# Moving the set-up of an attention kernel: first statistics and transposes earlier, W1 tilted in period zero, row vectors broadcast by copies

### What is the reference?

```python
qn = layer_norm(Q, ln_q_g, ln_q_b)
q, k, v = heads(qn @ Wq + bq), heads(KV @ Wk + bk), heads(KV @ Wv + bv)    # 16 heads of 16
attn = softmax(q @ k.T / 4)
x1 = Q + (merge(attn @ v) @ Wo + bo)
h = layer_norm(x1, ln_ff_g, ln_ff_b)
x2 = x1 + silu(h @ W1 + b1) @ W2 + b2                                      # W1 is 256 x 1024
q_phi, k_phi = elu(x2), elu(KV)
x3 = x2 + (q_phi @ (k_phi.T @ KV)) / (q_phi @ k_phi.sum(0) + 1e-6)
out = layer_norm(x3, gamma, beta)
```

### What does the change do?

Six things are changed. (1) VectorE takes batch 0's row statistics as its first work, and GpSimd fills `k_stack` after it has made their scale and shift. (2) In period 0 TensorE transposes the normalised x before the key and value projection, and ScalarE makes the high part of it at once; VectorE makes the low part of Wq after that of x. (3) The tilt of W1 moves from period 2 (behind the transposes of x, in banks 2 and 3 of X) to the end of the query projection of period 0 (banks 0 and 1 of S); VectorE's tilting moves to the start of period 1, the splitting of W1 into period 1, and the first scores wait for the tilted W1. (4) Only `bo` (plus bv through Wo) still goes through TensorE, in two pieces in period 1 into bank 2 of X; `b2`, `gamma` and `beta` are copied from DRAM to all 128 partitions by DMA. (5) `b1` is loaded with the other weights, into another tile. (6) The first query copies into `q_stack` are issued by ScalarE, no longer by SyncE behind the key copies.

```diff
-            for i, v in enumerate((bo, b2, gamma, beta)):
-                sp.dma_start(rows[:, i * D:(i + 1) * D], v.rearrange("(a d) -> a d", a=1)).then_inc(dense_small_loaded, 16)
+            sp.dma_start(b1_row, b1.rearrange("(a d) -> a d", a=1)).then_inc(b1_loaded, 16)
+            sp.dma_start(bo_row, bo.rearrange("(a d) -> a d", a=1)).then_inc(dense_small_loaded, 16)
             load_weight(w2_in, W2, w2_loaded)
+            for dst, v in ((b2_all, b2), (gamma_all, gamma), (beta_all, beta)):
+                sp.dma_start(dst[:], v.rearrange("(a d) -> a d", a=1).to_broadcast([P, D])).then_inc(rows_loaded, 16)
...
-                    for copy in (copy_keys, copy_queries) if is_first(f) else (copy_queries, copy_keys):
-                        copy()
+                    if not is_first(f):
+                        copy_queries()
+                    copy_keys()
...
-            def ffn_tilt(f):
-                pe.wait_ge(v_copied, done(f))
-
+            def ffn_tilt():
+                pe.wait_ge(wo_w1_loaded, 16 * 2)
                 pe.wait_ge(b1_loaded, 16)
                 pe.wait_ge(dense_spread, 1)
                 for i in range(2):
                     n = slice(i * BANK, (i + 1) * BANK)
                     for k in range(KD):
-                        nc.tensor.matmul(X[:, 2 + i], ff_tilt_wide[:, k], w1_in[:, k, n], start=(k == 0), stop=False)
-                    last = nc.tensor.matmul(X[:, 2 + i], ff_tilt_row[:], b1_row[:, n], start=False, stop=True)
+                        nc.tensor.matmul(S[:, i], ff_tilt_wide[:, k], w1_in[:, k, n], start=(k == 0), stop=False)
+                    last = nc.tensor.matmul(S[:, i], ff_tilt_row[:], b1_row[:, n], start=False, stop=True)
                 last.then_inc(b1_ps, 1)
 
-            def spread_rows():
-
-                pe.wait_ge(wo_w1_loaded, 16 * 2)
-                pe.wait_ge(dense_small_loaded, DENSE_SMALL_COUNT)
-                pe.wait_ge(dense_spread, 1)
-                for k in range(KD):
-                    nc.tensor.matmul(S[:, 2, 0:D], bv_wide[:, k], wqkvo_in[:, 3, k], start=(k == 0), stop=False)
-                nc.tensor.matmul(S[:, 2, 0:D], ones[0:1, 0:P], rows[:, 0:D], start=False, stop=True)
-                for i, o in ((1, S[:, 2, D:2 * D]), (2, S[:, 3, 0:D]), (3, S[:, 3, D:2 * D])):
-                    last = nc.tensor.matmul(o, ones[0:1, 0:P], rows[:, i * D:(i + 1) * D], start=True, stop=True)
-                last.then_inc(rows_ps, 1)
+            def spread_bo(f, k):
+                if k == 0:
+                    pe.wait_ge(v_copied, done(f))
+                    pe.wait_ge(wo_w1_loaded, 16 * 2)
+                    pe.wait_ge(dense_small_loaded, DENSE_SMALL_COUNT)
+                    pe.wait_ge(dense_spread, 1)
+                nc.tensor.matmul(X[:, 2, 0:D], bv_wide[:, k], wqkvo_in[:, 3, k], start=(k == 0), stop=False)
+                if k == KD - 1:
+                    nc.tensor.matmul(X[:, 2, 0:D], ones[0:1, 0:P], bo_row, start=False, stop=True).then_inc(rows_ps, 1)
...
             def linear_state(b, d, f):
...
-                if is_first(b):
-                    pe.wait_ge(w1_set, 1)
...
                     if is_first(f):
                         query_tilt()
+                        x_columns(f)
                         pe.wait_ge(proj_set, 1)
...
                 if f is not None:
-                    if is_first(f):
-                        x_columns(f)
                     k_columns(f, a, e)
                 up(1, [0])
                 if a is not None:
                     if is_first(a):
-                        pe.wait_ge(dense_set, 1)
+                        pe.wait_ge(w1_set, 1)
                     scores(a, b, e, 0, 0)
                     scores(a, b, e, 0, 1)
                 up(1, [1])
                 if b is not None:
                     project_o(b)
+                if a is not None and is_first(a):
+                    spread_bo(f, 0)
...
-                if b is not None and is_first(b):
-                    ffn_tilt(f)
+                if a is not None and is_first(a):
+                    spread_bo(f, 1)
...
                     project_q(f)
                     if is_first(f):
-                        spread_rows()
+                        ffn_tilt()
...
@@ ScalarE
                     if is_first(f):
                         normalise_x()
+                        x_high()
                         act.wait_ge(wq_set, 1)
                         nc.scalar.copy(wq_hi[:], wq_raw[:]).then_inc(wq_hid, 1)
...
                 if a is not None and is_first(a):
                     w2_high()
+                    w1_high()
...
                     columns_hi(q_hi, 1).then_inc(q_hid, 1)
                     if is_first(f):
+                        act.wait_ge(q_split, done(f))
+                        for part, src in enumerate((q_hi, q_hi, q_lo)):
+                            act.dma_start(q_stack[32 * part:32 * part + 32, f.slot].bitcast(F32), src[:].bitcast(F32)
+                                          ).then_inc(q_stacked, 16)
                         wo_high()
-                if b is not None and is_first(b):
-                    w1_high()
...
@@ VectorE
                     if is_first(f):
                         set_up_query()
                         x_low()
+                        query_low()
                     if a is not None and is_first(a):
-                        dense_rows()
+                        w1_tilted()
...
-                if b is not None and is_first(b):
-                    w1_tilted()
+                if a is not None and is_first(a):
+                    dense_rows()
+                    w1_low()
...
+            dve.wait_ge(x_loaded[0], 16)
+            row_stats(0, xs[:, 0], stat1)
+            mean_variance(0, stat1, mv1, Batch(0, 0))
             dve.wait_ge(gain_loaded, 16 * 2)
...
@@ GpSimd
-            periods(pool, period)
+            def fill_key_rows():
+                pool.wait_ge(fixed_set, FIXED_COUNT)
+                G.memset(k_stack[:].bitcast(F32), 0.0).then_inc(k_fixed, 1)
+                for n, rows_ in enumerate((4, 3, 2, 1)):
...
+            periods(pool, period, fill_key_rows)
```

More of the change, by code:

```diff
@@ L128, in build @@
         wq_raw = hn
-        rows = probs[0:1].rearrange("o h q -> o (h q)")[:, 0:4 * D]
-        b1_row = x3_tiles[0:1, 1:3].rearrange("o i t e -> o (i t e)")
+        bo_row = probs[0:1].rearrange("o h q -> o (h q)")[:, 0:D]
+        b1_row = x1_b2[0:1].rearrange("o s t e -> o (s t e)")
         bq_row = aug[0:1, 0]
@@ L142, in build @@
             sem(n) for n in ("wq_loaded", "wkv_loaded", "small_loaded", "w2_loaded", "dense_small_loaded"))
-        gain_loaded, wo_w1_loaded, b1_loaded = sem("gain_loaded"), sem("wo_w1_loaded"), sem("b1_loaded")
+        gain_loaded, wo_w1_loaded, b1_loaded, rows_loaded = sem("gain_loaded"), sem("wo_w1_loaded"), sem("b1_loaded"), sem("rows_loaded")
         passed, ones_set, wq_ordered, fixed_set, ident_set = (
@@ L182, in build @@
         y_set, yg_set, y_out_set = (sem(n) for n in ("y_set", "yg_set", "y_out_set"))
-        SMALL_COUNT, DENSE_SMALL_COUNT, FIXED_COUNT = 16 * 3, 16 * 7, 3
+        SMALL_COUNT, DENSE_SMALL_COUNT, FIXED_COUNT = 16 * 3, 16 * 4, 3
         block = es.enter_context(nc.Block())
@@ L298, in period @@
                     load_c(g)
-                if a is not None and is_first(a):
-                    sp.wait_ge(proj_set, 1)
-                    sp.dma_start(b1_row, b1.rearrange("(a d) -> a d", a=1)).then_inc(b1_loaded, 16)
                 if a is not None:
@@ L568, in attend @@
                         pe.wait_ge(v_copied, done(f))
+                        if is_first(a):
+                            pe.wait_ge(dense_set, 1)
                 for c in range(4):
@@ L742, in period, with x_high @@
                     columns_hi(qpT_hi, 1).then_inc(qpT_hid, 1)
+                def x_high():
+                    act.wait_ge(xT_ps, done(f))
+                    wait(act, q_ps, number(f))
+                    columns_hi(xT_hi, 1).then_inc(xT_hid, 1)
                 def normalise_x():
@@ L790, in period @@
                 gate(2)
[L791 to L794, removed]
+                if f is not None and not is_first(f):
+                    x_high()
                 hidden_hi(1)
@@ L850, in _ @@
             V.memset(ff_tilt_row[:], 1.0 / D).then_inc(ones_set, 1)
[L851 to L862, removed]
             def set_up_projections():
@@ L883, in set_up_query, with query_low @@
                 last.then_inc(wq_set, 1)
+            def query_low():
                 dve.wait_ge(wq_set, 1)
@@ L910, in w1_tilted @@
                     last = V.scalar_tensor_tensor(out=w1_in[:, k], in0=w1_in[:, k], scalar=cols[:, 5, k:k + 1],
-                                                  in1=X[:, 2:4].rearrange("p b n -> p (b n)"), op0=ALU.mult, op1=ALU.add)
+                                                  in1=S[:, 0:2].rearrange("p b n -> p (b n)"), op0=ALU.mult, op1=ALU.add)
```

(32 more changed lines are left out.)

### What did one profiled run look like?

The page is one execution under the profiler, slowest core; times in us unless marked ns, Lnnn a source line. Parts: engine busy times, 40 slices in busy tenths (PEclk is TensorE's granted clock), DMA queues, the critical chain, the costliest instruction groups (busy, mean ns, idle before and its releaser), DMA issues.

```text
span 928.6 us, 21799 instructions
## 1 busy us (share of the span) xinstructions
PE 893.5 (96%) x7646; PEld 817.6 (88%) x7646; DVE 673.9 (73%) x1546; ACT 578.1 (62%) x1259; POOL 557.6 (60%) x911
## 2 busy tenths in 40 slices
PE   5789999999999999999999999999999999999995
PEld 3558999999999999999999999999999999998885
DVE  5566777777777777777777777777777777777755
ACT  3446667666666766666676666667666666666542
POOL 5223366656666675666667566656765656676556
PEclk9699999999999999999999999999999999999998
DMA  6433344433344443334444433444442244443000
GB/s 184 80 52 58 60 80 80 65 64 61 65 69 81 80 64 69 61 62 68 80 81 69 67 61 59 68 80 82 74 66 61 54 69 80 80 76 53 14 13 34
DMA packets 56249, 63.30 MB, mean 68 GB/s; under 512 B 8006, under 2 KB 43595, under 8 KB 56140
## 3 DMA queue, kind: packets, MB, share of 16 engines
q1 hardware_dynamic: 56140, 61.91, 38.3%
HBM read 15.48 MB, written 8.39 MB: 26 GB/s over the span
## 4 chain that ended last, share of the span: by engine, by line
PE 89%; DVE 4%; ACT 2%; issue 2%; POOL 1%; DMA 1%; SPq 1%; POOLq 0%; DVEq 0%; ACTq 0%
PE X L541 19%; PE X L445 18%; PE X L328 17%; PE S L557 7%; PE X L571 6%; PE S L461 6%; PE S L328 5%; PE X L369 5%; PE S L407 3%; PE S L369 2%; PE X L385 1%; DVE neg_max L953 1%; POOL k_stack L1195 1%; PE S L494 1%; DMA q_stack<-q_lo 1%
## 5 line engine op out<-in xcount | busy, mean ns | idle before, releaser
L1247 POOL TENSOR_TENSOR a_lo<-act_f,a_hi 128x512 fp32r<-128x512 f32 x128 | 163.8, 1293 | 176.3 <-ACT a_hi L701 176.3
L830 ACT ACTIVATE probs_all<-S 120x512 f32<-120x512 f32 x256 | 135.2, 602 | 29.8 <-PE S L557 29.8
L445 PE MATMUL X<-hT_lo,w_hi 128*128 128x256 f32 x512 | 148.2, 289 | 0.0
L707 ACT ACTIVATE late<-X 128x512 f32<-128x512 f32 x128 | 75.8, 592 | 112.7 <-PE X L445 112.7
L541 PE MATMUL X<-w_lo,a_hi 128*128 128x256 f32 x512 | 145.2, 284 | 0.0
L445 PE MATMUL X<-hT_hi,w_lo 128*128 128x256 f32 x512 | 143.0, 279 | 0.0
L445 PE MATMUL X<-hT_hi,w_hi 128*128 128x256 f32 x512 | 142.9, 279 | 0.0
L541 PE MATMUL X<-w_hi,a_hi 128*128 128x256 f32 x512 | 142.4, 278 | 0.0
L541 PE MATMUL X<-w_hi,a_lo 128*128 128x256 f32 x512 | 142.4, 278 | 0.0
L953 DVE TENSOR_REDUCE neg_max<-S 128x8 f32<-128x960 f32 x128 | 141.1, 1145 | 0.3 <-PE S L461 0.3
L961 DVE SCALAR_TENSOR_TENSOR act_f<-late,X 128x512 f32<-128x512 f32 x128 | 87.1, 681 | 36.2 <-ACT late L707 36.0
(11 more groups left out here) (174 smaller groups left out, 2414.1 us busy)
## 6 DMA issues: line engine op xcount, KB each, us to landing
q_stack<-q_hi SPq DMA_DIRECT2D x64, 256.0 KB, 5.1
xs<-in_x_dram SPq DMA_DIRECT2D x32, 256.0 KB, 2.7
q_stack<-q_lo SPq DMA_DIRECT2D x32, 256.0 KB, 7.0
out_dram<-x_tiles SPq DMA_DIRECT2D x31, 256.0 KB, 2.1
k_stack<-k_hi SPq DMA_DIRECT2D x128, 60.0 KB, 4.2
cs<-in_ctx_dram SPq DMA_DIRECT2D x32, 120.0 KB, 2.2
k_stack<-k_lo SPq DMA_DIRECT2D x64, 60.0 KB, 4.0
act_f<-in_L_xattn_W_dram SPq DMA_DIRECT2D x1, 1024.0 KB, 8.3
```

Source lines behind the costliest of these rows:

```text
L445: last = nc.tensor.matmul(o, (w1_hi, w1_lo)[s][:, c, m * P:(m + 1) * P], (hT_hi, hT_lo)[v][:, c], start=(n == 0), stop=(n == len(parts) - 1))
L707: nc.scalar.activation(th[:, u % 2], X[:, 2 + u % 2], ACT.Tanh, scale=0.5).then_inc(th_set, 1)
L830: nc.scalar.activation(probs[:, 2 * p:2 * p + 2], S[0:LK, p % 4].rearrange("k (h q) -> k h q", h=2), ACT.Exp).then_inc(probs_set, 1)
L1247: G.tensor_tensor(a_lo[:, u], act_f[:, u], a_hi[:, u].bitcast(F32), ALU.subtract).then_inc(a_split, 1)
```

### How long did it take before?

| | before |
|---|---|
| time, median of 3 runs | 932.34 us (931.25 to 935.21) |
| profiled execution | 930.4 us, span 928.6 us |
| TensorE (PE) busy | 893.5 us, 96% |
| VectorE / ScalarE / GpSimd busy | 673.9 / 578.1 / 557.6 us |
| mean granted TensorE clock, 0 to 20, 20 to 30, 30 to 40, 40 to 50, 50 to 60 us | 0.93 to 1.00, 0.73, 0.61, 0.70, 1.00 |
| chain that ended last, whole span | PE 89%, DVE 4%, ACT 2%, issue 2% |
| chain that ended last, first 80 us | led by POOL `k_stack` 9.0%, DMA `q_stack<-q_lo` 8.6%, PE L557 8.1% |

### What did the forecast say?

TensorE was taken as the bound, so time won in the first four periods should reach the end: 4.2 + 0.7 = 4.9 us, from 932.3 to 927.4 us. Predicted 927.3 us, range 923.3 to 931.0.

### What happened to the run time?

The edit saved 0.53% of the run time.

The changed kernel takes 927.82 us (median of 13 runs, 926.44 to 929.87); the kernel before took 933.19 us in the 13 runs beside it (931.16 to 935.21). The ratio is 0.9947, 95% interval 0.9936 to 0.9957. Timed once more on another chip it took 928.43 us against 932.14 us, ratio 0.9954 (0.9940 to 0.9968). The profiled execution took 927.86 us with a span of 926.0 us, 2.6 us under the span of before; the table says why that is less than the medians differ.

The account below looks back on a forecast made before the run.

Parts of the forecast that it names:

- 4.2 us from period two: Period two: gain from taking out W1's tilting matmuls and VectorE's work behind them, 3 us plus 1.2 us.
- 0.7 us from periods zero and one: Periods zero and one: net of added tilt, removed row products and earlier start, scores start at about 30 us, 0.7 us earlier.
- the largest term, 3 us: Period two: the transposed scores start about 3 us earlier with the tilt of W1 gone.
- The maxima and the second norm of batch 0: Period two: VectorE and transpose work that must still be made, so not all 10.5 us come back.
- The other 1.2 us: Period two: 1.2 us more gained because ScalarE no longer splits W1 in front of the exponentials.
- the tilt at 7 us with the clock low for part of it: Period zero: six wide matmuls added where four row products of about 4 us stood, taken as 7 us.
- the 10 us named for the slow side: Period zero: tilt wholly at the low clock, with other delays ending at 936 us; chance of slower 0.04.
- The head, 2.5 us earlier at the query projection: Period zero: normalising x moves from 13.74 to about 9 us, so the query projection starts about 2.5 us earlier.
- The first scores, 0.7 us earlier, held by the tilt: Period one: first scores start at about 30 us, 0.7 us earlier, waiting for the tilt with 2.39 us of VectorE.
- Query copies on a second queue: Period zero: query copies leave on a second queue, so the scores' wait for them, to 30.73 us, goes.
- The split of W1 falls into waits.: Period one: ScalarE's and VectorE's split of W1 falls into their waits; no cost was counted.

Follow-up runs that it names:

- the one with fillers: The changed kernel with six more matmuls that do no work of the reference, before period 2's first scores and output projection: 927.67 us, ratio 0.9949.

### Why was the prediction right, and which term of it was not?

The prediction was 927.3 us, 0.54 for a gain of over 0.5%; measured were 927.82 us and a ratio of 0.9947. The sum was 4.2 us from period two and 0.7 us from periods zero and one; the medians differ by 5.4 us in one comparison and 3.7 us in the other. By the means of two profiles of each kernel, 1.1 us came up to the first scores of period two, 2.7 us from there to the attention rows of the next period, and 0.7 us behind them. The gain came where it was expected, but the largest term, 3 us, was 0.6 to 1.3 us: that the total came out so close is partly luck.

**The main cause.** The tilt of W1 (six wide matmuls, 5.97 us) is gone from period two's chain and costs little where it stands now, because the change makes room for it in period zero: the query projection starts 2.7 us earlier (15.43 after 18.09 us), and the four row products that stood behind it, 3.7 us from 20.33 us on, are gone. The second context projection starts at 25.25 us with the tilt in front of it, where it started at 25.37 before. With the tilt put back into period two and all else as changed, TensorE stood idle for 6.14 us at that place, waiting for ScalarE and VectorE, and although nothing filled that time, the transposed scores of period one came only 0.1 us earlier (40.21 instead of 40.34 us). What the move costs behind them is in the part on the split of W1. No part does this alone: the tilt's move by itself, with the row products and the late head kept, took 933.12 us (1.9 thousandths slower than before), the change without the early head 932.67 us (no difference), the change without the tilt's move 930.15 us (2.4 thousandths faster), all together 5 thousandths faster. A kernel with the early head and the row products kept in front of the tilt was not run.

**Period two, 4.2 us: the places were right, the larger term was not.** From its first scores to the attention rows of the next period the kernel before took 22.4 and 23.9 us in two profiles, the changed one 20.2 and 20.7 us: 1.7 to 3.7 us less. Of this the prediction gave 3 us to an earlier start of the transposed scores; counted from the period's first scores, they came 0.6 to 1.3 us earlier (14.2 and 14.7 after 15.5 and 15.3 us). The maxima and the second norm of batch 0 took over as said. What the estimate left out is the clock: with the tilt gone, the output and the query projection ran at the lower clock in both profiles of the changed kernel, 2.94 and 2.83 us in the first, where they had taken 1.69 and 1.63 us. That is 2.4 us more, about what is missing. That this is the reason is likely, not shown. The other 1.2 us, for ScalarE no longer splitting W1 in front of the exponentials, held: the exponentials start 0.6 us after the transposed scores (67.14 after 66.58 us) where it had been 1.4 us (68.94 after 67.54), 0.8 us less, and the wait of 0.96 us for them inside the transposed scores is gone. Against the second profile of the kernel before this stretch gained 2.6 us, most of the rest being probability products at the lower clock there (3.61 against 2.17 us).

**Period zero, the tilt at 7 us with the clock low for part of it.** It took 5.97 us, all at the full clock. Without the early head the same matmuls took 6.5 us in one profile, and with the tilt moved alone 11.5 us in an execution of 942.11 us: the 10 us named for the slow side were real. What decides between them the runs do not show. The Trainium skill, TensorE: Matmul & The Clock Gate, section "What's actually happening", has the clock gate set by how busy TensorE has been recently. The tilt at full speed behind work from 10.96 to 17.6 us with one break of half a microsecond agrees with that; the tilt at half speed behind 8 us of unbroken work does not fit it without more.

**The head, 2.5 us earlier at the query projection.** 15.43 after 18.09 us, 2.7 us, as said. Putting it back cost 4 to 5 us (932.67 us), more than its own length: in that trace TensorE is on the chain from the query projection to the second context projection, which runs at the lower clock (2.67 us for 1.66), and the transposed scores of period one start 3.8 us late.

**The first scores, 0.7 us earlier, held by the tilt.** They started 1.4 us earlier (29.29 after 30.73 us) and did not wait for the tilted W1, which VectorE had ready at 27.6 us, but for the key copies. By the first scores of period two this lead was lost against one profile of the kernel before (52.34 after 52.00 us) and not against the other (54.59); the part below on the split of W1 says where.

**Query copies on a second queue.** Here the step failed: the wait for the queries went, and the wait for the keys took its place (1.49 us, to 29.29 us). With the query copies back on SyncE the first scores started at 29.11 us, and the kernel took 928.36 us. The Trainium skill, DMA: Bandwidth & Descriptors, section "Issuing engines are not separate DMA queues", states that copies issued by different engines run on the same DMA engines and interleave, and that only issue time is saved. This agrees: the last query copy was issued 1.8 us earlier (20.32 against 22.08 us) and landed at 29.0 us either way.

**"The split of W1 falls into waits."** True for ScalarE and for VectorE's own chain, not for GpSimd: the prediction put the split's effect on its neighbour at nothing. VectorE's split stands at 37.98 to 40.32 us, beside GpSimd's sum of x and bo, which took 3.58 us. With the split back in period two and the sum at the same place it took 1.41 us, the load of x behind it went out at 39.42 instead of 41.74 us, and the first scores of period two started at 51.27 instead of 52.34 us. Against the kernel before, the load of x and the statistics were 2.8 us later (41.74 after 38.93, 45.04 after 42.25), and with them VectorE's W2 split in front of the next context columns. Moving bo in front of the first scores, where the sum took 1.53 us, gave 926.57 us, ratio 0.9929 (0.9912 to 0.9946) against 0.9947 (0.9936 to 0.9957). The Trainium skill, SBUF — State Buffer, section "SBUF: two separate sides", states that a VectorE instruction with two SBUF inputs and a GpSimd instruction that reads SBUF lock each other out of a shared port pair for a whole instruction. The rows agree: 2.2 us more for GpSimd, and VectorE's split ran on for 2.2 us after GpSimd's start.

**The range.** 923.3 to 931.0 us held every run of the changed kernel (926.44 to 929.87). That its profile shows 2.6 us where the medians show more is the kernel before: its first profile (930.4 us) was one of its fastest executions, and a second one had a span of 933.1 us, 4.2 us behind already at the attention rows of period three, with matmuls at the low clock in other stretches.

What stays open: whether the low clock in period two of the changed kernel costs anything that could be had back. Six matmuls put into its waits left the time at 927.67 us, and the clock fell at other places in that execution.

### What carries over to other kernels?

A piece of set-up moved out of a busy stretch is worth its time only if it lands in a hole of the engine that sets the pace, so look for the hole first, and make it if it isn't there: here the tilt's move alone gave nothing, and with the room that the early head and the dropped row products made, 2 to 2.7 us. Where work is moved beside another engine's, look at what that engine shares with it and at what waits behind it: x plus bo at 3.58 us held a load, and the versions with bo made earlier lie 0.6 to 2 us lower in the median. A gain of half a percent in a start-up with a changing clock is read from medians and from two profiles of each kernel, not from one pair.

### What did the runs show of the hardware that was not expected?

- TensorE ran at half speed behind 8 us of unbroken work: six matmuls in 11.5 instead of 5.97 us in one execution of the same code whose other runs went down to 932.18 us; that one took 942.11 us.
- The profile's clock column can miss it: 1.00 for the stretch in which every matmul took twice its time, and 1.00 from 10 to 20 us of the changed kernel, where matmuls of 512 columns started 0.43 us apart and later 0.23 us.
- Where the clock falls in the first 80 us differs between executions of code that is the same up to there: from 30 to 40 us it was 0.51 and 0.52 in two profiles of the changed kernel, and 1.00 in the one with fillers, which come later. The durations agree: the second eight score matmuls of period one took 2.27 us in the changed kernel (from 31.23 us), and 0.71 and 0.72 us in two pieces in the one with fillers.
- GpSimd's two additions of 128x256, 1.4 to 1.5 us otherwise, took 3.58 us beside VectorE's subtraction of two SBUF tiles. In the kernel before, GpSimd's `var_eps`, 0.2 us elsewhere, took 2.03 us from 43.68 us on, beside VectorE's split of W2 (43.40 to 45.66 us).
